# The transposes of the mixed sums issued behind the fourth step's unit instead of ahead of it

**Trace summary.** How to read it: one execution, slowest core, us unless ns; L and a number is a source line. 1 busy time by engine, 2 the same in 40 slices (tenths; PEclk the granted TensorE clock), 3 DMA queues, 4 the chain that set the end, 5 groups by cost and what they waited for, 6 DMA issues and landing times.

```text
span 144.4 us, 4045 instructions
## 1 busy us (share of the span) xinstructions
PE 136.0 (94%) x1489; PEld 98.3 (68%) x1489; DVE 104.5 (72%) x388; ACT 72.8 (50%) x246; POOL 67.9 (47%) x123
## 2 busy tenths in 40 slices
PE   7999999999899999999999999999999999899981
PEld 5556677666466667767676767676767676688881
DVE  2206699999878887785878587768785878676661
ACT  0404764666746575455545554555455535433830
POOL 2301165666656455435544554455445544884030
PEclk9999999999999999999999999999999999999999
DMA  3986995000000000000100010001000100010102
GB/s 78 310 272 181 289 339 156 2 7 0 0 5 0 0 0 5 2 2 5 36 0 0 5 36 0 7 2 36 5 0 0 36 5 0 2 36 0 36 5 73
DMA packets 5859, 7.12 MB, mean 49 GB/s; under 512 B 976, under 2 KB 4304, under 8 KB 5840
## 3 DMA queue, kind: packets, MB, share of 16 engines
q1 hardware_dynamic: 5616, 6.83, 14.7%
q10 hardware_dynamic: 224, 0.04, 0.1%
HBM read 5.81 MB, written 1.05 MB: 48 GB/s over the span
## 4 chain that ended last, share of the span: by engine, by line
PE 71%; DVE 14%; DMA 5%; ACT 4%; issue 3%; SPq 2%; DVEq 0%
PE unit L640 36%; PE gates L619 14%; PE down L702 5%; PE gates L583 5%; DMA whh<-in_L_cond_W_hh_dram 5%; DVE wlo L899 3%; DVE early L853 2%; PE route L652 2%; ACT sc_add L423 2%; DVE sc_out L879 2%; PE turned L690 1%; DVE pre L870 1%; PE route L675 1%; PE unit L598 1%; DVE hT L886 1%
## 5 line engine op out<-in xcount | busy, mean ns | idle before, releaser
L304 POOL CAST hThi<-hT 128x64 fp32r<-128x64 f32 x32 | 10.7, 333 | 56.2 <-DVE hT L886 56.2
L640 PE MATMUL unit<-whi,hThi 128*128 128x512 f32 x80 | 34.2, 427 | 0.1
L640 PE MATMUL unit<-wlo,hThi 128*128 128x512 f32 x80 | 31.7, 396 | 0.0
L640 PE MATMUL unit<-whi,hTlo 128*128 128x512 f32 x80 | 31.5, 394 | 0.0
L619 PE MATMUL gates<-whh,hT 128*32 128x192 f32 x512 | 27.4, 332 | 1.6 <-DVE hT L886 1.2
L416 ACT ACTIVATE trz<-gates 128x128 f32<-128x128 f32 x32 | 8.8, 275 | 31.2 <-PE gates L619 31.2
L619 PEld LDWEIGHTS gates<-whh,hT 128*32 128x32 f32 x512 | 13.4, 109 | 11.6 <-issue 4.6
L879 DVE TENSOR_TENSOR_SCAN sc_out<-sc_mul,sc_add 128x128 f32<-128x128 f32 x32 | 13.8, 431 | 8.0 <-ACT sc_add L423 7.5
L640 PEld LDWEIGHTS unit<-whi,hThi 128*128 128x128 f32 x80 | 15.4, 192 | 5.0 <-issue 2.1
L640 PEld LDWEIGHTS unit<-wlo,hThi 128*128 128x128 f32 x80 | 15.0, 188 | 3.5
L927 DVE SCALAR_TENSOR_TENSOR p<-th,unit 128x256 f32<-128x256 f32 x40 | 15.9, 410 | 1.5 <-ACT th L444 1.5
(11 more groups left out here) (129 smaller groups left out, 239.1 us busy)
## 6 DMA issues: line engine op xcount, KB each, us to landing
xtok<-in_x_dram SPq DMA_DIRECT2D x8, 128.0 KB, 3.3
wraw<-in_L_ffn_w_gate_dram SPq DMA_DIRECT2D x2, 512.0 KB, 5.9
wraw<-in_L_ffn_w_up_dram SPq DMA_DIRECT2D x2, 512.0 KB, 6.9
out_dram<-ot SPq DMA_DIRECT2D x8, 128.0 KB, 2.1
wih<-in_L_cond_W_ih_dram SPq DMA_DIRECT2D x2, 384.0 KB, 4.1
whh<-in_L_cond_W_hh_dram SPq DMA_DIRECT2D x1, 512.0 KB, 6.7
whh<-in_L_cond_W_hh_dram SPq DMA_DIRECT2D x1, 256.0 KB, 5.3
wraw<-L_ffn_shared_w_gate_dram SPq DMA_DIRECT2D x1, 256.0 KB, 7.5
```

The lines of the kernel that those rows point to most:

```text
L304: pool.tensor_copy(hThi[:, c % 3, :, :, k], hT[:, c % 2, :, k, :]).then_inc(hThi_ready, 1)
L640: last = pe.matmul(dst, st[:, p % 3, s, :, :].rearrange("p b t -> p (b t)"), w[:, s, :, cols], start=(s == 0 and n == 0), stop=(s == KB - ...
```

**Timings so far.**

| | us |
|---|---|
| time, median of 3 runs | 145.73 (145.5 to 149.58) |
| the profiled execution's own time | 146.3 |
| its span in the profile | 144.4 |
| PE busy | 136.0 (94%) |
| DVE busy | 104.5 (72%) |
| ACT busy | 72.8 (50%) |
| POOL busy | 67.9 (47%) |

**Computes.**

```python
def cell(h, x):                                  # 32 steps, one after the other
    gi = x @ W_ih + b_ih
    gh = h @ W_hh + b_hh
    r, z = sigmoid(i_r + h_r), sigmoid(i_z + h_z)
    n = tanh(i_n + r * h_n)
    return (1 - z) * n + z * h

probs = softmax(xt @ w_router)                   # xt: the 1024 states, 128 experts
topk_p, topk_idx = top_k(probs, 4)
topk_w = topk_p / (sum(topk_p) + EPS)
basis = silu(xt @ w_gate) * (xt @ w_up)          # [T, K = 8, I = 128]
mixed = einsum('tek,tki->tei', mix[topk_idx], basis)
out = einsum('teh,te->th', mixed @ w_down, topk_w * expert_scale[topk_idx])
out = out + silu(xt @ shared_w_gate) * (xt @ shared_w_up) @ shared_w_down
result = x + out
```

**Change tried.** In the fourth step of a chunk, `filler` issues the chunk's fifth unit first, and then the transposes of the chunk before. It acts for chunks 1 to 6; chunks 1 to 5 lie within the recurrence, chunk 6 behind its end. Nothing else differs.

```diff
                     if k == 3:
+                        unit(NU * p + 4, range(KB))
                         if p >= 1:
                             turn_hidden(p - 1)
-                        unit(NU * p + 4, range(KB))
```

**Outcome.** Faster: a run takes 1.3% less time than it did.

The changed kernel took 143.48 to 144.21 us, the kernel before 145.46 to 146.12 us. The ratio is 0.9869 with a 95% interval of 0.9847 to 0.989, so the change saves 1.9 us (1.6 to 2.2 us). These figures leave out the slow runs of both kernels, 11 of 15 of the changed one (146.03 to 147.35 us) and 6 of 15 of before (148.07 to 149.58 us), whose larger share after the change is why the medians of all 15, 146.98 us against 145.97 us, point the other way.

The account below looks back on a forecast made before the run. The prediction took TensorE, busy 94% of the span, to set the pace. Waits of 5 x 0.27 + 0.63 = 2.0 us saved, less 0.1 for switches, gave 145.73 - 1.9 = 143.8 us, range 143.2 to 145.2.

Parts of the forecast that it names:

- The reading of the idle time: Ahead of the first of three transposes, TensorE's six idle times labelled "issue", 2.0 us, are waits for GpSimd's mixed sums.
- All of it on the chain: At the six places ahead of the transposes, the whole wait counts as gain: 5 x 0.27 + 0.63 = 2.0 us.
- Nothing removed but the idle time: On TensorE, only the wait for the mixed sums goes; the transposes cost what they cost before.
- 0.1 us charged for new switches: On TensorE, new switches between the transposes and the state's matmuls take 0.1 us off the 2.0 us saved.
- The time ahead of the next state: Next state ready at 115.45, its matmuls start at 116.19, so they can move up by 0.3 us.
- The way to a loss, through ScalarE: In five chunks ScalarE sits on late transposes, starting the gates' next tanh 0.5 us later: loss about 0.6 us, 146.3 us.

**Why the prediction was right.**

The main cause is that TensorE, which sets the pace of this kernel, stood still in six places for the mixed sums that GpSimd had not finished, 2.0 us in all, and that the change fills these places with the fifth unit's matmuls, which don't need the sums. The numbers that show it are the times from the first matmul of the state to the last residual addition: 131.44 us before and 129.46 us with the change. With the transposes left at their old place, but the first one reading a tile that is ready, so that they don't wait for GpSimd, it was 129.09 us. With one more addition of 0.46 us on GpSimd ahead of the mixed sums it was 134.20 us in the old order and 129.49 us in the new one.

- **The reading of the idle time.** The prediction took the 2.0 us that the profile calls "issue" for a wait, because the transpose started 0.09 us after GpSimd's last addition had ended. That held. With 0.46 us more on GpSimd in the old order, this idle time grew to 4.8 us and the work between the two marks by 2.76 us, which is six times 0.46 us. In a kernel that turned the two shared tiles first and the mixed one last, 0.34 us stayed ahead of the mixed one behind the recurrence, and there the profile named GpSimd.
- **All of it on the chain.** The prediction counted the whole idle time as gain, five times 0.27 us and once 0.63 us, 2.0 us. Between the two marks the work fell by 1.98 us. A chunk's period in the recurrence fell from 14.50 to 14.26 us, 0.24 us instead of 0.27; five of these are 1.2 us, and the rest, close to 0.8 us, came behind the recurrence.
- **Nothing removed but the idle time, and 0.1 us charged for new switches.** Here two terms were too small, and they nearly cancel. With the wait gone and the order kept, 2.35 us were saved, 0.35 us more than the idle time, because the first transpose is also charged less when it hasn't waited: 0.26 us instead of 0.30 us in each chunk of the recurrence, 0.16 us behind it. The new order then costs 0.37 us against that kernel, not 0.1 us, most of it in the recurrence, where a chunk takes 14.26 us instead of 14.20 us. So the transposes and the unit don't cost on TensorE what they cost before: the first transpose went from 0.30 to 0.11 us, the unit from 1.39 to 1.59 us in the recurrence and to 1.49 us behind it. That the forecast of 1.9 us met the measured 1.9 us so closely is in part luck; that it lay near 2 us is not.
- **The time ahead of the next state.** The state's matmuls were to move up by 0.3 us without meeting the state. They did: the state is ready 0.49 us ahead of them in the changed kernel, 0.74 us before.
- **The way to a loss, through ScalarE.** The prediction saw 0.4 us between the end of ScalarE's copy of the transposes and the gates that its next tanh needs, and a loss if the copy came later than they did. ScalarE does stand longer, 4.3 us in six waits for the transposes instead of 0.9 us in one. But its copy ends at 118.48 us and the next gates are there 0.33 us later, and so in each of the five chunks, so nothing is passed on. This rests on the traces; no run delayed ScalarE's copy further. By this margin a loss would begin, as an estimate, with about 0.3 us more.
- **The time.** 143.8 us was forecast; the changed kernel took 143.48 to 144.21 us.

**What to carry to other kernels.**

Where an engine that sets the pace goes through its instructions in order and stands idle ahead of one of them, look for work behind it that needs nothing of what is missing, and check three margins before moving it up: that the input is ready by the later place, that the reader of the moved result has slack, and that the next link of the recurrence is there earlier than needed. All three can be read from the timeline of one chunk. A label such as "issue" is no proof that an engine waits for nothing: compare the idle time's end with the ends on the other engines. The new place also has room: 0.46 us more on GpSimd ahead of each of the mixed sums cost 2.76 us in the old order and nothing in the new one. And a wait can be priced before it is moved: a kernel without it, in the old order and with wrong numbers in its output, gives what there is to gain (2.35 us here, of which the new order kept 1.98 us).

**What the runs showed of the hardware.**

TensorE's first microseconds differ from execution to execution, and by more than the change is worth. The state's first matmul started between 8.98 and 12.97 us in the six profiled executions, of six kernels that have the same instructions up to there. Beside what follows, this start is all that sets their times apart: in each of the six, the device time is the start of the state's first matmul, plus the time from there to the last residual addition, plus 4.7 to 4.8 us (147.17 = 12.97 + 129.46 + 4.74 for the changed kernel, 143.21 = 8.98 + 129.49 + 4.74 for the one in the changed order with one more addition on GpSimd). In the kernel before, six of the matmuls that only keep TensorE busy and the first eight of the input's took 0.82 and 0.53 us:

```profile
6.52 0.82 PE L773 MATMUL turned<-empty 128*128 128x256 bf16 x6
7.30 0.53 PE L583 MATMUL gates<-wih,xT 128*32 128x192 f32 x8
```

The same instructions in the changed kernel's trace took 1.8 and 1.6 times as long:

```profile
7.57 1.49 PE L773 MATMUL turned<-empty 128*128 128x256 bf16 x6
...
8.99 0.87 PE L583 MATMUL gates<-wih,xT 128*32 128x192 f32 x8
...
10.33 2.15 PE L583 MATMUL gates<-wih,xT 128*32 128x192 f32 x24
```

The granted clock is recorded as 1.00 in both for the whole time, which is the level of 2.4 GHz, and TensorE had been busy without a break from 1.05 us on in both. The records of the granted clock thus don't show what differs here. A clock at the level of 1.2 GHz would fit durations of nearly twice the length, but no row shows it, and the cause stays open. The Trainium skill, "TensorE: Matmul & The Clock Gate", Part 1, says that the moment of the rise varies from run to run and warns that the records of the clock have been seen to be unreliable; the durations here would agree with both. It puts the cost of the ramp (the time at the lower level at the start) at under 1% of a typical kernel's span; if the ramp is what differs here, the start of the state's first matmul differed by 12.97 - 8.98 = 3.99 us between executions, 2.8% of 143.7 us, and the measurement decides.

What comes first behind the input's matmuls is charged more in the chain than behind the transposes or in their stream: a unit 1.59 against 1.39 us, a transpose 0.26 against 0.11 us, and 0.30 us where idle time lies between. It isn't so for every change of kind: the state's matmuls take 0.79 us behind the transposes as behind the unit. The Trainium skill, "TensorE: Matmul & The Clock Gate", Part 2, says that a single matmul can't hide the draining of the array while those in a stream do. The charge agrees with that at most in part, since 0.15 of the 0.19 us is there without any idle time. Moving the unit ahead of the transposes thus mostly moved the charge along with the first place: the stretch with the unit and the three transposes took 1.92 us, against 1.87 us (0.26 + 0.11 + 0.11 + 1.39) in the old order without the wait.
